# Batch 1's projections ahead of the first scores, two kinds of bank in turn at both ends, the last norm on VectorE

## What was changed

Batch 1's projections (the tasks in `AHEAD`) are issued ahead of step -1 on TensorE, ScalarE and GpSimd, with two more waits for the banks they share with batch 0. The loads at the start change their order: the biases are issued after the keys' weights, batch 1's x after the first half of batch 0's queries, the output weights last. Batch 0's first eight pairs for maxima take `s1_pair` and `s2_pair` in turn, as do batch 15's last eight pairs for weights. The last step has lists of its own on three engines, with the output projection's pieces earlier. The last batch's norm moves from ScalarE to VectorE, one half of the rows after the other, in place in `resid`; batch 14's scale and offset move from GpSimd to VectorE.

```diff
...
-SP_FIRST = [("c", 1), ("x", 1), ("k_out", 0), ("scan", 4), ("scan", 5), ("scan", 6), ("q_out0", 0), ("scan", 7), ("wo", 0), ("stack_k", 0),
-            ("stack0", 0), ("q_out1", 0), ("stack1", 0)]
+def moved(work, name, k, follows):
+    left = [w for w in work if w[0] != name]
+    at = [w[0] for w in left].index(follows) + 1
+    return left[:at] + [(name, k)] + left[at:]
+PE_LAST = [("mturn3", 16), ("y0.0", 20), ("y1.0", 21), ("y0.1", 24), ("y1.1", 25), ("y0.2", 26), ("y1.2", 26), ("y0.3", 27),
+           ("y1.3", 27)]
+ACT_LAST = moved(ACT_WORK, "norm1", 41, "norm0")
+POOL_LAST = moved(POOL_WORK, "bias", 20, "attn1")
+SP_FIRST = [("c", 1), ("k_out", 0), ("scan", 4), ("scan", 5), ("stack_k", 0), ("scan", 6), ("q_out0", 0), ("x", 1), ("scan", 7),
+            ("stack0", 0), ("q_out1", 0), ("stack1", 0), ("wo", 0)]
+AHEAD = ("c1", "x0", "x1", "k", "v", "q0", "q1", "q2", "q3")
...
+    def last_step(t):
+        return isinstance(t, int) and t == NB - 1
+    def weight_bank(b, i):
+        return s1_pair if isinstance(b, int) and b == NB - 1 and i >= PAIRS // 2 and i % 2 else s2_pair
...
+    def is_ahead(t, name, b):
+        return isinstance(t, int) and t == -1 and b == 1 and name.split(".")[0] in AHEAD
+    def ahead(work):
+        for s in range(BEATS):
+            for name, b, b_par in placed(work, -1, 1, s):
+                if is_ahead(-1, name, b):
+                    yield name, b, b_par
+    def max_bank(b, i):
+        return s2_pair if isinstance(b, int) and b == 0 and i < PAIRS // 2 and i % 2 else s1_pair
...
                             sp.wait_ge(out_ready, LT * b + lt + 1)
-                            sp.dma_start(out[b, lt * P:(lt + 1) * P, :], normed[:, lt, :]).then_inc(y_out, 16)
+                            sp.dma_start(out[b, lt * P:(lt + 1) * P, :], resid[par][:, lt, :]).then_inc(y_out, 16)
                     else:
...
             sp.dma_start(stage_wk, w_k.rearrange("(c p) n -> p c n", p=P)).then_inc(w_in[0], 16)
+            sp.dma_start(biases[:, :], b_qkv).then_inc(biases_in, 16)
             sp.dma_start(stage_wv, w_v.rearrange("(c p) n -> p c n", p=P)).then_inc(w_in[1], 16)
...
                 sp.dma_start(stage_wq[:, :, cols], w_q.rearrange("(c p) n -> p c n", p=P)[:, :, cols]).then_inc(w_in[2 + half], 16)
-            sp.dma_start(biases[:, :], b_qkv).then_inc(biases_in, 16)
...
                                             ALU.add).then_inc(resid_biased, 1)
-                if name == "factors":
+                if name == "factors" and not (isinstance(b, int) and b == NB - 1):
                     norm_scale(b)
-                if name in ("gamma0", "gamma1") and not (isinstance(b, int) and b == NB - 1):
+                if name in ("gamma0", "gamma1") and not (isinstance(b, int) and b >= NB - 2):
                     gamma_beta(b, int(name[5]))
...
                 for s in range(BEATS):
-                    for name, b, b_par in placed(POOL_WORK, t, par, s):
-                        task(name, b, b_par)
-                    if isinstance(t, int) and t == -1 and s == 4:
+                    for name, b, b_par in placed(POOL_LAST if last_step(t) else POOL_WORK, t, par, s):
+                        if not is_ahead(t, name, b):
+                            task(name, b, b_par)
+                    if isinstance(t, int) and t == -1 and s == 6:
                         pool.wait_ge(wo_high, 1)
...
+            def last_factors(b):
+                for lt in range(LT):
+                    pool.wait_ge(norm_stats, 2 * LT * b + 2 * lt + 2)
+                    pool.sem_inc(pool_passed)
+                    pool.wait_ge(normed_act, LT * b)
+                    nc.gpsimd.tensor_scalar(rstd[:, lt:lt + 1], mean_var[:, lt, 1:2], EPS, None, ALU.add).then_inc(norm_factors, 1)
+                    pool.wait_ge(norm_factors, 4 * b + 2 * lt + 1)
+                    nc.gpsimd.tensor_tensor(rstd[:, lt:lt + 1], rstd[:, lt:lt + 1], power[:, lt:lt + 1], ALU.pow).then_inc(norm_factors, 1)
             for t in STEPS_BEFORE:
+                if t == -1:
+                    for name, b, b_par in ahead(POOL_WORK):
+                        task(name, b, b_par)
                 step(t, t % 2)
...
                 step(t, t % 2)
+            last_factors(NB - 1)
...
-                due(pe, s1_used, PAIRS * b + i)
-                score_pair(s1_pair, par, i, STACK).then_inc(s1_ready, 1)
+                in_turn = isinstance(b, int) and b == 0 and i <= PAIRS // 2
+                due(pe, s1_used, PAIRS * b + i - (1 if in_turn else 0))
+                score_pair(max_bank(b, i), par, i, STACK).then_inc(s1_ready, 1)
...
-                due(pe, exp_done, PAIRS * b + i)
-                score_pair(s2_pair, par, i, MROWS).then_inc(s2_ready, 1)
+                if i == 0 and isinstance(b, int) and b == 0:
+                    pe.sem_inc(pe_passed)
+                    pe.wait_ge(s1_used, PAIRS // 2)
+                    pe.sem_inc(pe_passed)
+                last_pairs = isinstance(b, int) and b == NB - 1 and i > PAIRS // 2
+                if last_pairs and i == PAIRS // 2 + 1:
+                    pe.wait_ge(s1_used, PAIRS * NB)
+                else:
+                    due(pe, exp_done, PAIRS * b + i - (1 if last_pairs else 0))
+                score_pair(weight_bank(b, i), par, i, MROWS).then_inc(s2_ready, 1)
...
                             pe.wait_ge(w_low, 1)
+                        if isinstance(b, int) and b == 1:
+                            pe.wait_ge(proj_high, 4)
                     project_half(kv_bank(par)[:, 0:S], wk, slice(0, P), turned[0], part)
...
                             pe.wait_ge(w_low, 3)
+                        if isinstance(b, int) and b == 1:
+                            pe.wait_ge(proj_high, 6)
                     if part == 0 and m == 2:
...
                         scores(b, b_par, i)
-                    tasks = list(placed(PE_WORK, t, par, s))
+                    tasks = [w for w in placed(PE_LAST if last_step(t) else PE_WORK, t, par, s) if not is_ahead(t, w[0], w[1])]
                     for name, b, b_par in tasks:
...
             for t in STEPS_BEFORE:
+                if t == -1:
+                    for name, b, b_par in ahead(PE_WORK):
+                        task(name, b, b_par)
                 step(t, t % 2)
...
                     act.wait_ge(w_low, 4)
+                if i == 2 and isinstance(b, int) and b == 0:
...
                     due(act, pv_done, QUADS * b + i // 2 - 1)
-                nc.scalar.activation(probs[:, 2 * (i % 4):2 * (i % 4) + 2, :], s2_pair[:, :, :], ACT.Exp).then_inc(exp_done, 1)
+                nc.scalar.activation(probs[:, 2 * (i % 4):2 * (i % 4) + 2, :], weight_bank(b, i)[:, :, :], ACT.Exp).then_inc(exp_done, 1)
...
                     nc.scalar.activation(max_rows[:, g, 0, :], neg_max[:, g, :], ACT.Copy).then_inc(top_high, 1)
-                if name in ("norm0", "norm1"):
+                if name in ("norm0", "norm1") and not (isinstance(b, int) and b == NB - 1):
                     lt = int(name[4])
...
                         exp_pair(b, i, general)
-                    for name, b, b_par in placed(ACT_WORK, t, par, s):
+                    for name, b, b_par in placed(ACT_LAST if last_step(t) else ACT_WORK, t, par, s):
+                        if is_ahead(t, name, b):
+                            continue
                         task(name, b, b_par)
...
                                 weight_high(2 + half, stage_wq, wq, SCALE, slice(half * H // 2, (half + 1) * H // 2))
-                        if isinstance(b, int) and b == 1 and name == "x1":
+                        if isinstance(b, int) and b == 0 and name == "mhigh0":
                             act.wait_ge(w_in[4], 16)
...
             step(-2, 0, False)
+            for name, b, b_par in ahead(ACT_WORK):
+                task(name, b, b_par)
             act.wait_ge(flag_set, 1)
...
                 grp, st, pair = pair_at(i)
+                bank = max_bank(b, i)
                 dve.wait_ge(s1_ready, PAIRS * b + i + 1)
...
                         dve.wait_ge(mask_loaded, 16 * (b + 1))
-                    tile = s1_pair[:, :, :].rearrange("p k (n l) -> p (k n) l", n=2)
+                    tile = bank[:, :, :].rearrange("p k (n l) -> p (k n) l", n=2)
                     nc.vector.tensor_tensor(tile, tile, mask_t[par][:, st, :].unsqueeze(1).broadcast_to([P, 4, L]),
...
                 nc.vector.tensor_reduce(tops[:, grp, st, :].rearrange("p (k n) -> p k n", k=2)[:, :, 16 * pair:16 * (pair + 1)],
-                                        s1_pair[:, :, :].rearrange("p k (n r) -> p k n r", r=32), AX.X, ALU.max,
+                                        bank[:, :, :].rearrange("p k (n r) -> p k n r", r=32), AX.X, ALU.max,
                                         apply_transpose=True).then_inc(s1_used, 1)
...
                 st = pair_at(i)[1]
-                tile = s2_pair[:, :, :].rearrange("p k (n l) -> p (k n) l", n=2)
```

(50 more changed lines are left out.)

## What the kernel has to compute

```python
q = x @ Wq + bq; k = ctx @ Wk + bk; v = ctx @ Wv + bv
scores = einsum('bkgld,bksd->bkgls', q, k) / sqrt(16) + mask
attn = softmax(scores, axis=-1)
out = einsum('bkgls,bksd->bkgld', attn, v) @ Wo + bo
x = out + x
y = (x - mean(x)) * rsqrt(var(x) + 1e-6) * gamma + beta
```

## Baseline

| | before |
|---|---|
| median time, 3 runs | 663.87 us (663.83 to 665.39) |
| profiled execution: its own time | 659.39 us |
| its span | 657.6 us |
| TensorE busy | 600.0 us (91%) |
| VectorE busy | 514.4 us (78%) |
| ScalarE busy | 422.8 us (64%) |
| GpSimd busy | 345.2 us (52%) |
| mean granted TensorE clock | 0.957 of full speed |

### One profiled run, no edit

One profiled execution on the slowest core, in us unless ns is written; L12 is line 12 of the kernel. 1 busy time (PEld: TensorE's weight loads), 2 busy tenths in 40 slices (PEclk: granted clock), 3 DMA queues, 4 the chain that ended last, 5 costly groups with the idle time before them and its releaser, 6 DMA issues.

```text
span 657.6 us, 12076 instructions
## 1 busy us (share of the span) xinstructions
PE 600.0 (91%) x3746; PEld 323.9 (49%) x3746; DVE 514.4 (78%) x691; ACT 422.8 (64%) x679; POOL 345.2 (52%) x425
## 2 busy tenths in 40 slices
PE   2448899999999999999999999999999999997973
PEld 2435364645555555555555554646455554542412
DVE  2726777888888888888888888888888878888744
ACT  4214667676767677676867677676767676765551
POOL 5314433475565656474664666464755556543343
PEclk9759899999999999999999999999999999997977
DMA  8983726356382726456462817365563827072011
GB/s 310 297 190 117 174 87 176 124 135 188 100 227 75 190 89 170 156 138 193 106 208 81 230 63 177 128 160 171 129 193 94 229 77 183 31 175 76 35 33 64
DMA packets 58177, 95.05 MB, mean 145 GB/s; under 512 B 13728, under 2 KB 36256, under 8 KB 58144
## 3 DMA queue, kind: packets, MB, share of 16 engines
q1 hardware_dynamic: 58144, 94.66, 50.5%
HBM read 64.23 MB, written 29.36 MB: 142 GB/s over the span
## 4 chain that ended last, share of the span: by engine, by line
PE 87%; DMA 4%; DVE 4%; SPq 2%; ACT 2%; issue 1%; POOL 0%; POOLq 0%; DVEq 0%
PE s_pair L495 26%; PE work_bank L473 23%; PE sum_bank L528 19%; PE work_bank L480 16%; PE turn_bank L540 3%; DMA q_stack<-q_scratch 2%; DVE tops L746 2%; DMA biases<-in_b_qkv 1%; ACT probs L645 1%; PE turn_bank L575 1%; DMA q_scratch<-q_parts 0%; DVE wq_l L826 0%; SPq L254 0%; SPq L255 0%; DVE resid L792 0%
## 5 line engine op out<-in xcount | busy, mean ns | idle before, releaser
L746 DVE TRANSPOSE_TENSOR_REDUCE tops<-s_pair 128x32 f32<-128x1024 f32 x256 | 318.7, 1245 | 100.6 <-PE s_pair L495 91.6
L645 ACT ACTIVATE probs<-s_pair 128x1024 f32<-128x1024 f32 x256 | 262.0, 1024 | 174.5 <-PE s_pair L495 171.8
L495 PE MATMUL s_pair<-q_stack,k_stack 50*128 50x512 f32 (+1 forms) x1024 | 194.3, 453 | 26.0 <-DVE tops L746 12.3
L495 PEld LDWEIGHTS s_pair<-q_stack,k_stack 50*128 50x128 f32 (+1 forms) x1024 | 78.5, 187 | 134.7 <-DVE tops L746 85.2
L528 PE MATMUL sum_bank<-probs,v_ones 128*32 128x512 f32 x1024 | 140.0, 619 | 1.1 <-ACT probs L645 1.1
L401 POOL TENSOR_TENSOR attn_l<-attn,attn_h 128x256 fp32r<-128x256 f32 x64 | 47.1, 736 | 76.7 <-ACT attn_h L675 76.7
L473 PE MATMUL work_bank<-xT_h,wq_h 128*128 128x256 f32 x256 | 78.4, 306 | 4.7 <-DVE wq_l L826 4.7
L444 POOL TENSOR_TENSOR resid<-resid,bo_row 128x1024 f32<-128x1024 f32 x16 | 38.0, 2375 | 65.7 <-DMA resid<-in_x 65.7
L473 PE MATMUL work_bank<-xT_l,wq_h 128*128 128x256 f32 x256 | 72.0, 281 | 0.0
L473 PE MATMUL work_bank<-xT_h,wq_l 128*128 128x256 f32 x256 | 71.9, 281 | 0.0
L473 PEld LDWEIGHTS work_bank<-xT_h,wq_h 128*128 128x128 f32 x256 | 49.0, 191 | 27.7 <-issue 27.4
(11 more groups left out here) (75 smaller groups left out, 774.1 us busy)
## 6 DMA issues: line engine op xcount, KB each, us to landing
q_scratch<-q_parts SPq DMA_DIRECT2D x32, 512.0 KB, 3.9
q_stack<-q_scratch SPq DMA_DIRECT2D x64, 256.0 KB, 4.9
c_full<-in_ctx_cols SPq DMA_DIRECT2D x16, 512.0 KB, 5.3
x_full<-in_x_cols SPq DMA_DIRECT2D x16, 512.0 KB, 5.9
q_stack<-q_scratch SPq DMA_DIRECT2D x64, 128.0 KB, 5.7
resid<-in_x SPq DMA_DIRECT2D x16, 512.0 KB, 4.7
out_y<-normed SPq DMA_DIRECT2D x15, 512.0 KB, 5.8
k_scratch<-k_parts SPq DMA_DIRECT2D x16, 256.0 KB, 2.1
```

The costliest lines, as they stand in the source:

```text
L495: last = nc.tensor.matmul(dst[:, h, :], k_stack[par][r, grp, st * P:(st + 1) * P], q_stack[par][r, GROUPS * grp + 2 * pair:GROUPS * grp + ...
L645: nc.scalar.activation(probs[:, 2 * (i % 4):2 * (i % 4) + 2, :], s2_pair[:, :, :], ACT.Exp).then_inc(exp_done, 1)
L746: nc.vector.tensor_reduce(tops[:, grp, st, :].rearrange("p (k n) -> p k n", k=2)[:, :, 16 * pair:16 * (pair + 1)], s1_pair[:, :, :].rearra ...
```

## A guess before measuring

From some 80 us on TensorE was taken as the limit, so only the start and end could gain: 5 + 6 = 11 us off 663.87, giving 653 us, between 647 and 659.

## On the chip

Faster: a run takes 1.1% less time than it did.

| | before | after |
|---|---|---|
| median time, 4 runs each | 664.1 us (663.83 to 665.39) | 656.09 us (655.21 to 660.02) |
| ratio, 95% interval | | 0.9891 (0.9853 to 0.9929) |
| profiled execution: its own time, span | 659.39, 657.6 us | 656.9, 655.1 us |
| mean granted TensorE clock | 0.957 | 0.958 |

The kernel is faster by 8.0 us; the interval allows 4.7 to 9.8. The two profiled executions differ by only 2.5 us, because the one of before was 4.5 us quicker than its timed runs. So the stages have to be compared one by one, and with more than two traces.

A forecast was written before the change was run, and what follows sets the result against it.

The forecast's parts named there:

- the start: Stretch up to batch 1's first scores: projections ahead fill TensorE's idle time, scores start near 69 instead of 74.1, 5 us earlier.
- the end: Batch 15's last pairs, output projection and norm: savings of 3, 1 and 2 us, 6 us in the sum.
- Two banks in turn for the last eight pairs: Batch 15's last score and exponential pairs: 1.6 us a pair falls to some 1.1 to 1.3, saving 3 us.
- the output projection behind the last weighted sums: At the end: its 21 matmuls (5.96 us) shrink to the last quarter behind its attention chain, saving 1 us.
- the norm in halves on VectorE: Last batch's norm, at the kernel's end: 8.8 us falls to about 6.5, saving 2 us.
- The first score: Batch 0's first score, at 38.94 us before: batch 1's query projections end near 41, so it comes 2 us later.
- The step that failed: At the start: sixteen turns counted straight from the first score, 28 us in all, so batch 1's first scores start near 69.
- sixteen turns: Score pairs and maxima before batch 1's first scores: eight in alternate banks 1.3 us each, eight in one bank some 2.0; 28 us.

## Looking back

### Why the prediction was right in its range, and wrong in one half of its sum

The forecast was 653 us, 11 off 663.87: 5 from the start and 6 from the end. It came to 656.09, 8.0 off the 664.1 measured beside it, inside the range of 647 to 659. The range held because it was wider than the half that was missing, not because the start's sum was right.

**Main cause.** The gain is the end's. With only the change's end (two banks for the last eight pairs, the last step's lists, the last norm on VectorE) the kernel takes 656.95 us (ratio 0.9883, 0.9825 to 0.9941), within the intervals as much as the whole change (0.9891, 0.9853 to 0.9929); with only its start (batch 1's projections ahead, the loads in their new order, two banks for the first eight pairs) 661.19 us (0.9962, 0.9922 to 1.0002). The start's gain is eaten by one wait. VectorE must branch on the mask's flag, a value that says whether any mask entry is non-zero, before its first maximum. It gets that flag only after batch 1's projections, and takes the first maximum 7.9 us behind it, at 48.65 us, though two score pairs are ready at 41.84. With the flag's single matmul moved ahead of the last three of batch 1's query projections, some 4.5 us of TensorE's work, the change takes 649.88 us, 6.2 less (ratio to before 0.9791, 0.9736 to 0.9847).

**The end, forecast at 6 us, right.** Two banks in turn for the last eight pairs were to save 3 us, the output projection behind the last weighted sums 1, the norm in halves on VectorE 2. From the last maximum to VectorE's end it was 33.1 and 33.2 us in two traces of before, and 27.6 in three of the four traces with the new end (29.1 in that of the change as given, with the clock at 0.83 from 630 to 640 us): 5.5 us. Of it 3.0 to 3.3 us lie between the last maximum and the last transpose of sums (18.0 and 18.3 us before, 15.0 in those three, 16.5 in the change as given) and 2.2 to 2.6 behind (14.8 and 15.2 before, 12.5 to 12.6 in all four).

**The first score, forecast 2 us later than 38.94, right in the trace of the changed kernel**: 41.09 us. In the four traces with the new start, of four kernels, it ranges from 36.8 to 42.0 us; the granted clock from 30 to 40 us, while batch 1's projections run, was 1.00 in the two early ones and 0.81 and 0.66 in the two late ones.

**The step that failed: that VectorE would follow the first score at once.** The forecast let sixteen turns of 28 us begin with the first score at 41, and so had batch 1's first scores near 69. The sixteen turns took 28.4 us, but from a first maximum at 48.65, so batch 1's first maximum stood at 77.02 us, against 74.8 and 77.1 before. The trace of before had the wait in plain view: 8.97 us of "issue" (the profile shows nothing that VectorE waited for) ahead of its first maximum, from a flag at 32 us. It cost 1.4 us there, since the rest lay under the wait for batch 0's stack, and it was left out of the sum. What was missed is that the flag's matmul stands in TensorE's list behind whatever is put ahead of the first score. With the flag's matmul moved ahead, batch 1's first maximum came at 69.26 us. That this meets the forecast's 69 is luck: the first score stood at 37.57, 3.5 us earlier than in the change as given, and the sixteen turns took 31.2 us.

**What the wait consists of.** Between the flag and the maximum VectorE's program has only the read of the flag and the branch. Two packets of the DMA queue that the profile names "instruction" fall into that time, the last of them 5.8 us behind the flag and 2.1 ahead of the first maximum. With the loads of the output weights and all behind them in the queue moved behind the first maximum, the wait was 5.4 us instead of 7.9, the last packet 3.0 us behind the flag and 2.4 ahead of the maximum. The Trainium skill, page "Runtime: NRT & Kernel Launch", section "Instruction fetch mechanics", says that a taken branch whose target is not already at hand makes the engine fetch that code by DMA before it goes on; the rows agree in the place and in the packets, and no run separates the fetch from the branch itself. That the wait belongs to the late flag is shown; that it is the loading of code is the likeliest reading, not shown.

**What stays open.** The end's 5.5 us and the start's near zero make less than the 8.0 us measured; the rest is inside the interval. The time from batch 1's first maximum to the last one, which the change does not aim at, differs by up to 6 us between traces (by 5.7 between two of the kernel before). With the flag's matmul moved ahead the whole gain is 13.5 us, more than the 11 of the forecast; of the 7.8 us by which batch 1's first maximum came earlier in that trace, 3.5 stood already at the first score, where batch 1's x came earlier and the clock was higher. An early first score by itself did not bring the time: with the flag late and the output weights' loads moved behind the first maximum it stood at 36.84 us, and the kernel took 655.65 us.

### What to carry to other kernels

Before work is put ahead of a point in an engine's order, list what else stands at that point: a small matmul that another engine's branch hangs on is delayed by all of it. A long wait in the trace of before that "costs nothing", because another wait covers it, is a term of the sum as soon as the covering one moves. Where the granted clock changes from one execution to the next, compare stage by stage over several traces, since one pair here missed more than 5 of the 8 us.

### What the runs showed of the hardware

- Behind the branch on a value read from memory VectorE idled 9.0 us before (DMA engines at 76%), 7.9 after (104%), 7.0 with only the change's start (104%), and 5.4 with the later loads moved behind the first maximum (55%). With the flag's matmul moved ahead ScalarE idled 6.2 us in the same way behind its own branch. In the three of these waits of VectorE with the new start the last packet of the instruction queue lies 2.0 to 2.5 us ahead of the first maximum, however long the wait; before, where three fall into the wait, the last lies 0.9 us ahead.
- The granted clock fell to its lower level (0.50, so 1.2 of 2.4 GHz) after TensorE had worked 1.38 us of ten, and stayed there from 50 to 70 us though TensorE was then busy 7.29 and 8.97 us of each ten. With the flag's matmul moved ahead it was at 0.51 and 0.50 from 40 to 60 us, with TensorE busy 5.01 and 8.25.
- From batch 1's first maximum to the last one seven traces needed 546.6 to 553.0 us for the same work; in the slowest the clock was at 0.50 from 600 to 620 us. The ten batches from batch 2's first maximum on took 365.5 to 366.2 us in all seven.
